# An LSTM and a mixture of experts on one core: the third tile's gate inputs among the first recurrent steps, and a new order of TensorE's products

## The diff under test

No instruction is added or dropped; the orders of the engines change. On TensorE the third tile's `turn_xn(2)` and `gate_inputs(2)` go from behind step (1, 1) to between steps (1, 0) and (1, 1), `project(3)` and `project(4)` move ahead by a place, the 93 fillers are distributed anew, and the `mm1`, `mm2` and small products of the mixture are ordered otherwise. This is TensorE's part of the diff, whole up to the last change:

```diff
@@ -524,82 +524,84 @@
             open_banks()
             warm(12)
             project(0)
+            warm(3)
             mix_rows()
             warm(10)
             norm_hh()
             mix_weights()
             project(1)
             project(2)
+            project(3)
             turn_xn(0)
-            project(3)
+            project(4)
+            warm(2)
             gate_inputs(0)
-            project(4)
-            warm(25)
+            warm(40)
             recur(0, 1)
+            warm(4)
             turn_xn(1, "xn", 0)
-            warm(12)
+            warm(8)
             gate_inputs(1)
-            warm(2)
             turn_h(0, "xn", 1)
             warm(2)
             recur(1, 0)
-            warm(25)
-            turn_xf(0, "h", 0)
-            warm(5)
+            warm(2)
+            turn_xn(2, "h", 0)
+            warm(10)
+            gate_inputs(2)
+            turn_xf(0, "xn", 2)
             recur(1, 1)
+            mm1(0, 0)
             gate_hidden(0)
-            turn_xn(2, "xf", 0)
-            mm1(0, 0)
             mm1(0, 1)
+            mm2(0, 0)
             gate_logits(0)
-            gate_inputs(2)
+            turn_h(1, "xf", 0)
+            recur(2, 0)
             mm1(0, 2)
-            turn_h(1, "xn", 2)
-            recur(2, 0)
             mm1(0, 3)
-            mm2(0, 0)
             mm2(0, 1)
             mm1(0, 4)
+            mm2(0, 2)
+            turn_xf(1, "h", 1)
             mm1(0, 5)
+            mm1(0, 6)
             recur(2, 1)
-            turn_xf(1, "h", 1)
-            mm2(0, 2)
-            mm2(0, 3)
             gate_hidden(1)
             turn_xn(3, "xf", 1)
-            mm1(0, 6)
-            turn_comb(0)
-            gate_inputs(3)
-            mm2(0, 4)
-            turn_h(2, "xn", 3)
-            recur(3, 0)
+            mm2(0, 3)
             mm1(0, 7)
             gate_logits(1)
+            gate_inputs(3)
+            turn_h(2, "xn", 3)
+            turn_comb(0)
             mm1(1, 0)
+            recur(3, 0)
+            mm1(1, 1)
             expert_bias(0)
+            mm2(0, 4)
             mm2(0, 5)
             mm2(0, 6)
-            mm1(1, 1)
             mm2(0, 7)
+            turn_xf(2, "h", 2)
             mm1(1, 2)
             recur(3, 1)
-            turn_xf(2, "h", 2)
+            mm1(1, 3)
             mm2(1, 0)
-            mm1(1, 3)
             mm2(1, 1)
+            gate_hidden(2)
             mm1(1, 4)
-            gate_hidden(2)
+            mm1(1, 5)
             turn_xn(4, "xf", 2)
+            gate_logits(2)
             mm2(1, 2)
             mm2(1, 3)
-            gate_logits(2)
-            mm1(1, 5)
             gate_inputs(4)
-            mm1(1, 6)
             turn_h(3, "xf", 2)
             turn_comb(1)
+            mm1(1, 6)
+            recur(4, 0)
             mm1(1, 7)
-            recur(4, 0)
             expert_bias(1)
             mm2(1, 4)
             mm2(1, 5)
@@ -608,52 +610,52 @@
             mm2(1, 6)
             mm2(1, 7)
             mm1(2, 2)
+            recur(4, 1)
             mm1(2, 3)
             mm2(2, 0)
+            turn_xf(3, "h", 3)
             mm2(2, 1)
-            turn_xf(3, "h", 3)
+            mm2(2, 2)
             mm1(2, 4)
-            recur(4, 1)
-            turn_comb(2)
             mm1(2, 5)
-            mm2(2, 2)
             gate_hidden(3)
-            expert_bias(2)
             mm2(2, 3)
             mm1(2, 6)
+            turn_comb(2)
+            turn_h(4, "xf", 3)
             gate_logits(3)
             mm2(2, 4)
+            expert_bias(2)
             mm1(2, 7)
-            turn_h(4, "xf", 3)
             mm1(3, 0)
             mm2(2, 5)
+            mm2(2, 6)
             mm1(3, 1)
-            mm2(2, 6)
             mm1(3, 2)
             mm2(2, 7)
-            mm1(3, 3)
             mm2(3, 0)
             turn_xf(4, "h", 4)
+            mm1(3, 3)
+            mm1(3, 4)
+            turn_comb(3)
             mm2(3, 1)
-            mm1(3, 4)
+            gate_hidden(4)
             mm1(3, 5)
             mm2(3, 2)
-            gate_hidden(4)
+            gate_logits(4)
             mm1(3, 6)
-            turn_comb(3)
+            mm1(3, 7)
             mm2(3, 3)
-            gate_logits(4)
             mm2(3, 4)
-            mm1(3, 7)
+            mm2(3, 5)
             mm1(4, 0)
+            mm1(4, 1)
             expert_bias(3)
-            mm2(3, 5)
             mm2(3, 6)
-            mm1(4, 1)
+            mm2(3, 7)
             mm1(4, 2)
-            mm2(3, 7)
+            mm1(4, 3)
             mm2(4, 0)
-            mm1(4, 3)
             turn_comb(4)
             mm2(4, 1)
             mm1(4, 4)
```

GpSimd, ScalarE and VectorE follow with orders of their own. Of ScalarE's, the beginning:

```diff
             square_hh()
+            square_w1(0)
             take_mixed(0)
             take_mixed(1)
             xnT_copy(0)
             hh_high(0)
+            take_projections()
             hh_high(1)
             gates(0, 0)
-            take_projections()
+            square_w1(1)
             tanh_cell(0, 0)
-            square_w1(0)
+            square_w1(2)
+            square_w1(3)
             gates(0, 1)
             xnT_copy(1)
-            square_w1(1)
             tanh_cell(0, 1)
-            square_w1(2)
             gates(1, 0)
-            square_w1(3)
+            xnT_copy(2)
+            w1_high(0)
             tanh_cell(1, 0)
+            w1_high(1)
             xf_high(0)
```

Of VectorE's, the same stretch:

```diff
             hh_low(0)
             front(1, 3)
-            hh_low(1)
+            front(2, 0)
             front(1, 4)
+            front(3, 0)
+            front(2, 1)
             forget_input(0, 0)
             front(1, 5)
             new_cell(0, 0)
+            front(2, 2)
+            hidden(0, 0)
             front(1, 6)
-            front(2, 0)
-            hidden(0, 0)
-            front(2, 1)
+            hh_low(1)
+            front(3, 1)
+            front(2, 3)
             front(1, 7)
-            front(3, 0)
-            front(2, 2)
-            front(4, 0)
-            front(3, 1)
+            front(2, 4)
+            w1_sum()
+            front(2, 5)
             forget_input(0, 1)
+            front(2, 6)
             new_cell(0, 1)
-            front(4, 1)
-            front(2, 3)
+            front(3, 2)
             hidden(0, 1)
```

More of the change, by code:

```diff
@@ L293, in _ @@
             rstd_of(1, "a")
+            rstd_of(2, "a")
+            hidden_low(0, 0)
             rstd_of(1, "b")
-            hidden_low(0, 0)
-            rstd_of(2, "a")
+            rstd_of(2, "b")
             hidden_low(0, 1)
+            rstd_of(3, "a")
             ln_rstd(0)
-            rstd_of(2, "b")
             hidden_low(1, 0)
-            rstd_of(3, "a")
+            hidden_low(1, 1)
+            rstd_of(3, "b")
+            ln_rstd(1)
             rstd_of(4, "a")
-            hidden_low(1, 1)
-            ln_rstd(1)
             hidden_low(2, 0)
-            rstd_of(3, "b")
-            rstd_of(4, "b")
             hidden_low(2, 1)
@@ L310, in _ @@
             hidden_low(3, 0)
+            rstd_of(4, "b")
             hidden_low(3, 1)
@@ L800, in _ @@
             hh_high(0)
+            take_projections()
             hh_high(1)
             gates(0, 0)
-            take_projections()
+            square_w1(1)
             tanh_cell(0, 0)
-            square_w1(0)
+            square_w1(2)
+            square_w1(3)
             gates(0, 1)
             xnT_copy(1)
-            square_w1(1)
             tanh_cell(0, 1)
-            square_w1(2)
             gates(1, 0)
-            square_w1(3)
+            xnT_copy(2)
+            w1_high(0)
             tanh_cell(1, 0)
+            w1_high(1)
             xf_high(0)
             gates(1, 1)
-            z(0)
-            xnT_copy(2)
-            tanh_cell(1, 1)
-            gelu(0, 0)
+            gelu(0, 0)
+            tanh_cell(1, 1)
+            z(0)
             gelu(0, 1)
+            gates(2, 0)
             tanh_logits(0)
             gelu(0, 2)
-            gates(2, 0)
             gelu(0, 3)
             tanh_cell(2, 0)
-            w1_high(0)
-            tanh_gap(0)
             gelu(0, 4)
             xf_high(1)
+            tanh_gap(0)
+            gelu(0, 5)
             gates(2, 1)
-            gelu(0, 5)
             xnT_copy(3)
-            w1_high(1)
+            z(1)
+            w1_high(2)
             tanh_cell(2, 1)
+            gelu(0, 6)
+            gelu(0, 7)
             combT_copy(0)
-            z(1)
-            gelu(0, 6)
             gates(3, 0)
-            gelu(0, 7)
+            tanh_logits(1)
+            tanh_cell(3, 0)
             gelu(1, 0)
-            tanh_cell(3, 0)
-            tanh_logits(1)
-            w1_high(2)
             gelu(1, 1)
+            xf_high(2)
             gelu(1, 2)
-            xf_high(2)
             gates(3, 1)
             gelu(1, 3)
-            w1_high(3)
             z(2)
             tanh_gap(1)
+            w1_high(3)
+            xnT_copy(4)
             tanh_cell(3, 1)
-            xnT_copy(4)
             gelu(1, 4)
@@ L858, in _ @@
             gelu(1, 6)
```

(196 more changed lines are left out.)

## What the kernel has to compute

```python
h = layernorm(patches @ W + b, eps=1e-3) * gamma + beta
# LSTM on layernorm(h), 10 steps of 64 rows
gates = xt @ W_ih.T + b_ih + b_hh + h_prev @ W_hh.T
i, f, o = sigmoid(i), sigmoid(f), sigmoid(o); g = tanh(g)
c = f * c + i * g
h_prev = o * tanh(c)
h = h + hs
# mixture of experts on x = layernorm(h)
logits = relu(x @ gw1 + gb1) @ gw2 + gb2
combine = softmax of the two largest softmax(logits), 0 elsewhere
for e in range(8):
    out = out + combine[:, e] * (gelu(x @ we1[e] + be1[e]) @ we2[e] + be2[e])
h = h + out
```

## Where the time went without the edit

| what | us |
|---|---|
| three timed runs | 69.64, 70.92, 70.95 |
| median | 70.92 |
| the profiled execution's own time | 69.84 |
| its span | 67.8 |
| PE busy in it | 61.9 (91%) |
| DVE busy | 51.1 (75%) |
| ACT busy | 45.0 (66%) |
| POOL busy | 13.5 (20%) |

### One profiled run, no edit

One profiled execution on the slowest core, in us unless ns is written; L12 is line 12 of the kernel. 1 busy time (PEld: TensorE's weight loads), 2 busy tenths in 40 slices (PEclk: granted clock), 3 DMA queues, 4 the chain that ended last, 5 costly groups with the idle time before them and its releaser, 6 DMA issues.

```text
span 67.8 us, 2154 instructions
## 1 busy us (share of the span) xinstructions
PE 61.9 (91%) x710; PEld 56.8 (84%) x710; DVE 51.1 (75%) x261; ACT 45.0 (66%) x151; POOL 13.5 (20%) x39
## 2 busy tenths in 40 slices
PE   1999999899899999999999999999999999999600
PEld 0594499899689998999989999989999899989500
DVE  4128779998988998999988996957898389737700
ACT  0254177697577988979997667797977974786000
POOL 5303320532851172505000120101030000000000
PEclk9999999999999999999999999999999999999998
DMA  0898999300000000000001000000000100000000
GB/s 0 277 337 225 406 292 346 152 0 5 0 0 0 10 0 5 0 0 10 0 0 39 5 0 0 10 26 13 0 0 3 50 0 0 5 17 21 10 14 24
DMA packets 1979, 3.90 MB, mean 58 GB/s; under 512 B 165, under 2 KB 941, under 8 KB 1968
## 3 DMA queue, kind: packets, MB, share of 16 engines
q1 hardware_dynamic: 1674, 3.43, 15.2%
q10 hardware_dynamic: 294, 0.33, 1.5%
HBM read 3.44 MB, written 0.33 MB: 55 GB/s over the span
## 4 chain that ended last, share of the span: by engine, by line
PE 80%; DVE 9%; issue 2%; POOL 1%; ACT 1%; DVEq 0%; POOLq 0%
PE y L519 23%; PE gate_ps L394 6%; PE hid L489 6%; PE hid L428 5%; PE hid L430 5%; PE hid L429 5%; PE lg_ps L363 4%; DVE res L1153 4%; PE cb_ps L466 2%; PE gate_ps L408 2%; PE y L354 2%; PE gate_ps L412 2%; PE cb_ps L394 2%; PE hid L327 2%; PE turn_ps L382 2%
## 5 line engine op out<-in xcount | busy, mean ns | idle before, releaser
L769 ACT ACTIVATE hidT<-hid,cols_sb 128x128 f32<-128x128 f32 x80 | 23.7, 361 | 4.4 <-PE hid L430 3.7
L519 PE MATMUL y<-we_sb,hidT 128*128 128x128 f32 x144 | 21.5, 282 | 0.0
L519 PEld LDWEIGHTS y<-we_sb,hidT 128*128 128x128 f32 x144 | 18.3, 192 | 0.1
L1153 DVE SCALAR_TENSOR_TENSOR res<-y,comb,res 128x128 f32<-128x128 f32 x36 | 12.4, 346 | 1.9 <-PE y L519 1.0
L428 PE MATMUL hid<-xf_hi,we_hi 128*128 128x128 f16 x64 | 12.1, 219 | 0.0
L430 PE MATMUL hid<-xf_hi,we_lo 128*128 128x128 f16 x64 | 12.1, 219 | 0.0
L429 PE MATMUL hid<-xf_lo,we_hi 128*128 128x128 f16 x64 | 12.1, 219 | 0.0
L275 POOL TENSOR_TENSOR rstd<-ve,neg_half 128x1 f32<-128x1 f32 x10 | 6.1, 610 | 10.6 <-DVE ve L956 5.6
L363 PEld LDWEIGHTS lg_ps<-idle 128*128 128x128 f16 x93 | 6.5, 106 | 1.5 <-issue 1.4
L363 PE MATMUL lg_ps<-idle 128*128 128x128 f16 x93 | 7.1, 231 | 0.0
L428 PEld LDWEIGHTS hid<-xf_hi,we_hi 128*128 128x128 f16 x64 | 6.5, 101 | 0.3 <-ACT hidT L769 0.2
(11 more groups left out here) (147 smaller groups left out, 129.6 us busy)
## 6 DMA issues: line engine op xcount, KB each, us to landing
we_sb<-we SPq DMA_DIRECT2D x3, 512.0 KB, 7.0
we_sb<-we SPq DMA_DIRECT2D x1, 544.0 KB, 4.4
first_sb<-first SPq DMA_DIRECT2D x1, 352.0 KB, 3.1
cols_sb<-cols SPq DMA_DIRECT2D x1, 336.5 KB, 3.6
out<-res SPq DMA_DIRECT2D x5, 64.0 KB
whh_sb<-whh ACTq DMA_DIRECT2D x1, 256.0 KB, 3.5
xrest_sb<-xrest SPq DMA_DIRECT2D x1, 256.0 KB, 3.4
tokb_sb<-tokb ACTq DMA_DIRECT2D x1, 64.0 KB, 2.8
```

What stands on the lines that cost most here:

```text
L519: mm = pe.matmul(expert_out(t, e), hidT[e % 4][:, j, :], we2_sb[:, e, j, :], start=j == 0, stop=j == 1)
L769: a = nc.scalar.activation(hidT[e % 4][:, j, :], hid_ps[e % 2][:, j * P:(j + 1) * P], ACT.Gelu, bias=cols_sb[:, c:c + 1], scale=W1_BACK if ...
L1153: nc.vector.scalar_tensor_tensor(res[:, t, :], expert_out(t, e), comb[:, t % 2, e:e + 1], res[:, t, :], ALU.mult, ALU.add).then_inc(S[f"ac ...
```

## Forecast, written ahead of the run

TensorE was taken as the bound from the first gate inputs to the fifth tile's bias product. Terms -0.6 - 1.0 + 0.4 = -1.2 us, some given back by VectorE, gave 69.1 us, range 68.0 to 70.4 us.

## Measured

The edit cost 1.1% of the run time.

Over 20 runs each, the median went from 70.29 to 70.86 us, and the ratio to the kernel before is 1.011 (95% interval 1.008 to 1.014): the change makes the kernel slower by about 0.8 us. The ratio compares undisturbed runs alone, so it differs a little from the quotient of the medians.

The account below looks back on a forecast made before the run.

Parts of the forecast that it names:

- Fewer changes of operand type: TensorE from step (2, 0) on: 11 fewer returns from fp32 to fp16 products, a gain of 0.6 us.
- The price by runs of fp16 work: TensorE's second products: each return from fp32 to fp16 costs 0.055 us, counted over 30 fp16 runs before, 19 after.
- the 11 saved runs: TensorE from step (2, 0) on: 30 runs of fp16 work before and 19 after, worth 0.6 us.
- the 0.055 us: TensorE's second products: cost of each return to fp16, from 0.50 us for a single one against 0.445 in pairs.
- Third tile's gate inputs into the fillers' place: TensorE between steps (1, 0) and (1, 1): gate inputs replace fillers and idle time, a gain of about 1.0 us.
- What the early stretch costs: TensorE's start: 40 fillers instead of 25 before the first recurrent step, two projections moved ahead; a loss of 0.4 us.
- some given back by VectorE: After the sum of -1.2 us: VectorE returns part of the gain, with no size given.
- VectorE or ScalarE now holds an LSTM step: First LSTM steps: normalization and weight scale ahead; three steps waiting 0.7 us more each give 71.8 us; slower overall: 0.11.
- The end follows TensorE one to one: Up to the fifth tile's bias product: TensorE time gained or lost should reach the end, unless VectorE or ScalarE holds.

Follow-up runs that it names:

- the start partly undone: Changed kernel with VectorE's split moved, three early fillers dropped, first tile's turn before the fourth projection, ScalarE's first square behind the mixed weights: 69.73 us, ratio 0.995.

## Looking back

### Why the prediction was wrong

The forecast was a gain of 1.2 us, to 69.1 us; the kernel took 70.86 us, about 0.8 us more than before. The main cause of the measured outcome is that the changed order makes the first LSTM steps late, by 2.29 us at step (1, 1) (18.60 to 20.89 us), and TensorE, which has no spare time from there on, hands on to the end what its own savings of about 1.55 us don't pay back: 0.74 us.

- **Fewer changes of operand type, forecast at -0.6 us: the sum came out, its cause is not shown.** From step (2, 0) to the fifth tile's bias product TensorE needs 37.18 us in the changed kernel and 37.80 before, 0.62 us less. The price by runs of fp16 work doesn't fit the parts: 0.07 us came before the second tile's bias product and 0.55 behind, where 6 and 5 of the 11 saved runs lie, 0.33 and 0.28 us by that price. No run changed the number of runs alone, so that the sum fits may be luck. And the 0.055 us belongs to the other edge than I wrote, to the first fp32 product behind fp16 ones: a second product takes 0.50 us there and 0.445 behind another fp32 product, and a pair behind fp16 products 0.95 (40.55 to 41.50 us in the kernel before) where one behind an fp32 product takes 0.89. That doesn't alter the count.
- **Third tile's gate inputs into the fillers' place, forecast at -1.0 us: right.** From step (1, 1) to step (2, 0) the changed kernel wins 0.93 us, and with the gate inputs alone put back, step (2, 0) came 1.06 us and the end 1.04 us later, of which 0.12 was there at step (1, 1) already.
- **What the early stretch costs, forecast at +0.4 us: wrong, and this is the step that failed.** It measured 2.29 us at step (1, 1). I took TensorE as the bound there and priced only its fillers and projections. The 40 fillers in place of 25 cost nothing: by the 0.056 us that one takes they are over at 13.98 us (an estimate), and the product behind them, which waits for VectorE, starts at 14.40. What the other engines' new orders cost was left at "some given back by VectorE", with no price, though they stand in the diff.
- **"VectorE or ScalarE now holds an LSTM step", the strongest way to the other side: this is what happened in the main, at four places, and GpSimd, which it doesn't name, has a part in two of them.**
  - The first gate inputs came 0.90 us later. TensorE's turn of the first tile ahead of them came 0.86 us later (9.24 to 10.10 us): 0.13 was there at the first projection, about 0.3 are three fillers put ahead of the mixing of the weights' rows, and 0.44 is the fourth projection. In parallel ScalarE waits for the expert weights before it may take the mixed input weights. In the changed kernel's execution, with the weights there at 8.44 us, TensorE's side ended last; in that of the kernel with one weight split moved, with the weights there at 8.99 us, TensorE idled 0.38 us for ScalarE. Put on the kernel before alone, this start made the end later by as much as the first gate inputs (1.60 and 1.57 us in that execution, in which the weights landed at 9.73 us).
  - Step (0, 1) lost 0.42 us more, with TensorE idle for VectorE's low half of the recurrent weights.
  - Step (1, 0) lost 0.36 us, with TensorE idle for the second tile's normalized rows. VectorE, which makes them, had itself idled 0.44 us for GpSimd's `rstd`, now ordered behind a low half of h that took 0.61 us in place of 0.30. This place and the one before it are read from the waits, and no run took them away.
  - Step (1, 1) lost 0.61 us because GpSimd's low half of h took 0.95 instead of 0.35 us beside VectorE's split of the expert weights. With that split alone moved a little later, the low half took 0.31 us, step (1, 1) came 0.67 us and the end 0.68 us earlier, and the ratio to the kernel before fell from 1.011 to 1.004.

  That way to the other side had three delays of 0.7 us for a kernel at 71.8 us; there were four, of 0.36 to 0.90.
- **The end follows TensorE one to one: right.** Where two kernels differ only ahead of step (1, 1), or by one later wait that changed nothing, the delay there was found again in the fifth tile's bias product: 1.59 and 1.60 us for the start alone, 0.67 and 0.68 for the split moved, 0.33 and 0.33 for the start partly undone.

With the split moved and the start partly undone, the kernel took 69.73 us beside 69.93 for the kernel before (ratio 0.995, interval 0.989 to 1.001). So the savings of the change are real and its early orders spend them; a clear gain over the kernel before was not shown.

### What to carry to other kernels

When work is moved into a gap of one engine, price the work that must now come earlier on the engines that feed it, instruction by instruction, against the serial chain that passes there: here the fillers' place on TensorE was nearly free, but the orders of the four engines that came with the move made that chain 2.29 us late. Keep anything that waits for a late transfer out of the way of such a chain, since its landing differs from one execution to another (8.44 to 9.73 us here). And don't test halves of a fitted order by splicing alone: the early and the late half of the new order, each joined to the old one, took 1.030 and 1.028 of the time before where the whole took 1.011, and only single moves told the causes apart.

### What the hardware showed that was not expected

A small GpSimd instruction slows threefold beside a VectorE instruction: `h - h_hi` on 128x64 took 0.61 us beside a split of 128x384 and 0.95 beside one of 128x576. It took 0.31 us when that split started 0.25 us after it, beside two of VectorE's BATCH_NORM_STATS2, which read one tile. In the two slow ones it ended shortly after VectorE's instruction, at 14.42 and 20.83 us against 14.25 and 20.66. The Trainium skill's page "GPSIMD Engine Reference", section "Specifications", says that GpSimd's SBUF interfaces are "Shared with VectorE" with contention from VectorE instructions that have two SBUF inputs. The split is such an instruction (the weights and their high half both lie in SBUF), and the trace agrees, with 0.95 against 0.31 us.

The first part of the expert weights was there for ScalarE at 8.44 us in the changed kernel's execution, at 8.99 with the split moved, and at 9.73 with the start alone, though the transfers are issued alike. From issue to landing these 544 KB took 4.0, 4.5 and 5.3 us.
